# Projection stage of a transformer layer: one DMA for each stripe's x load, q store and k store, and for each v tile's store

## The diff under test

The four loads of a stripe of x become one. The eight q stores of a stripe become one, from a buffer that holds all eight tiles (two of `[128, 4096]` in place of two of `[128, 512]`); k is treated in the same way. The eight v stores of each 128 rows become one. The bytes, the destinations and the order in the queues stay.

```diff
@@ -150,7 +150,7 @@
             wcast = [SBA(f"wcast{i}", [128, HF], BF16) for i in range(2)]
             xnat = [SBA(f"xnat{i}", [128, 4 * E], F32) for i in range(2)]
             xtf_b = [SBA(f"xtf_b{i}", [128, 512], F32) for i in range(2)]
-            q_b = [SBA(f"q_b{i}", [128, 512], BF16) for i in range(2)]
+            q_b = [SBA(f"q_b{i}", [128, S], BF16) for i in range(2)]
             v_b = [SBA(f"v_b{i}", [128, E], BF16) for i in range(2)]
             brow = SBA("brow", [128, HF], F32)
 
@@ -252,11 +252,11 @@
                 tr.wait("sp", pe, stripe_pe_done[buf])
                 v_xld = 0
                 if "L" in sparts:
-                    for j in range(4):
-                        v_xld = tr.op("sp", lambda e, stp=stp, j=j, b=buf: e.dma_start(
-                            xnat[b][:, j * E:(j + 1) * E],
-                            x_d[stp * 512 + j * 128: stp * 512 + (j + 1) * 128, :]),
-                            sem=f"s_x{buf}", n=16)
+                    v_xld = tr.op("sp", lambda e, stp=stp, b=buf: e.dma_start(
+                        bass.AP(xnat[b], 0, [[4 * E, 128], [E, 4], [1, E]]),
+                        bass.AP(x_d.tensor, stp * 512 * E,
+                                [[E, 128], [128 * E, 4], [1, E]])),
+                        sem=f"s_x{buf}", n=16)
                 tr.wait("pe", f"s_x{buf}", v_xld)
                 for ec in range(NEC if "T" in sparts else 0):
                     tb = ec % 2
@@ -300,6 +300,10 @@
                         tr.wait("pe", "g_wc", v_wc)
                         tr.wait("pe", "g_bv", v_bv)
                     tr.wait("pe", dve, v_xtbf_l[stp])
+                sb_big = q_b[stp % 2]
+                if sub4 >= "b":
+                    tr.wait("dve", f"s_qk{stp % 2}", qk_buf_free[stp % 2])
+                vv = 0
                 for fc in range(NEC if sub4 >= "b" else 0):
                     qb = fc % 2
                     tr.wait("pe", dve, psq_free[qb])
@@ -312,15 +316,18 @@
                             start=(cc == 0), stop=(cc == NEC - 1))
                         v_mm = tr.op("pe", fn, sem=(pe if cc == NEC - 1 else None))
                     tr.wait("dve", pe, v_mm)
-                    tr.wait("dve", f"s_qk{qb}", qk_buf_free[qb])
-                    vv = tr.op("dve", lambda e, fc=fc, qb=qb: e.tensor_scalar(
-                        q_b[qb][:], psq[qb][:], bq_pp[:, fc:fc + 1], None, ALU.add),
-                        sem=dve)
+                    vv = tr.op("dve", lambda e, fc=fc, qb=qb, sb_big=sb_big: e.tensor_scalar(
+                        sb_big[:, fc * 512:(fc + 1) * 512], psq[qb][:],
+                        bq_pp[:, fc:fc + 1], None, ALU.add), sem=dve)
                     psq_free[qb] = vv
+                if sub4 >= "b":
                     tr.wait("sp", dve, vv)
-                    qk_buf_free[qb] = tr.op("sp", lambda e, fc=fc, stp=stp, qb=qb: e.dma_start(
-                        q_d[fc * 128:(fc + 1) * 128, stp * 512:(stp + 1) * 512],
-                        q_b[qb][:]), sem=f"s_qk{qb}", n=16)
+                    qk_buf_free[stp % 2] = tr.op(
+                        "sp", lambda e, stp=stp, sb_big=sb_big: e.dma_start(
+                            bass.AP(q_d.tensor, stp * 512,
+                                    [[S, 128], [128 * S, NEC], [1, 512]]),
+                            bass.AP(sb_big, 0, [[S, 128], [512, NEC], [1, 512]])),
+                        sem=f"s_qk{stp % 2}", n=16)
 
                 for j in range(4 if sub4 >= "c" else 0):
                     vb = j % 2
@@ -345,11 +352,11 @@
                         v_b[vb][:], psv[vb][:]), sem=dve)
                     psv_free[vb] = vv
                     tr.wait("gp", dve, vv)
-                    for p in range(NP):
-                        v_buf_free[vb] = tr.op("gp", lambda e, p=p, kc=kc, vb=vb: e.dma_start(
-                            bass.AP(v_d.tensor, (p * 128) * S + kc * 128,
-                                    [[S, 128], [1, 128]]),
-                            v_b[vb][:, p * 128:(p + 1) * 128]), sem=f"g_vst{vb}", n=16)
+                    v_buf_free[vb] = tr.op("gp", lambda e, kc=kc, vb=vb: e.dma_start(
+                        bass.AP(v_d.tensor, kc * 128,
+                                [[S, 128], [128 * S, NP], [1, 128]]),
+                        bass.AP(v_b[vb], 0, [[E, 128], [128, NP], [1, 128]])),
+                        sem=f"g_vst{vb}", n=16)
 
             nst_eff = nst if alvl >= 4 else 0
             for stp in range(nst_eff + 1):
@@ -408,16 +418,18 @@
                             start=(cc == 0), stop=(cc == NEC - 1))
                         v_mm = tr.op("pe", fn, sem=(pe if cc == NEC - 1 else None))
                     tr.wait("dve", pe, v_mm)
-                    tr.wait("dve", f"s_qk{qb}", qk_buf_free[qb])
-                    vv = tr.op("dve", lambda e, fc=fc, qb=qb: e.tensor_scalar(
-                        q_b[qb][:], psq[qb][:], bk_pp[:, fc:fc + 1],
+                    vv = tr.op("dve", lambda e, fc=fc, qb=qb, sb_big=sb_big: e.tensor_scalar(
+                        sb_big[:, fc * 512:(fc + 1) * 512], psq[qb][:],
+                        bk_pp[:, fc:fc + 1],
                         kap_pp[:, fc:fc + 1], ALU.add, ALU.subtract), sem=dve)
                     psq_free[qb] = vv
-                    tr.wait("sp", dve, vv)
-                    qk_buf_free[qb] = tr.op("sp", lambda e, fc=fc, stp=stp, qb=qb: e.dma_start(
-                        bass.AP(k_d.tensor, (fc * 128) * S + stp * 512,
-                                [[S, 128], [1, 512]]),
-                        q_b[qb][:]), sem=f"s_qk{qb}", n=16)
+                tr.wait("sp", dve, vv)
+                qk_buf_free[stp % 2] = tr.op(
+                    "sp", lambda e, stp=stp, sb_big=sb_big: e.dma_start(
+                        bass.AP(k_d.tensor, stp * 512,
+                                [[S, 128], [128 * S, NEC], [1, 512]]),
+                        bass.AP(sb_big, 0, [[S, 128], [512, NEC], [1, 512]])),
+                    sem=f"s_qk{stp % 2}", n=16)
 
             for _ in jobs_gen:
                 pass
```

## The computation

```
q = split(x @ Wq + bq); k = split(x @ Wk + bk); v = split(x @ Wv + bv)
pattern = einsum('bhid,bhjd->bhij', k, q) / sqrt(64)
prob = softmax(pattern, axis=-2)
out = einsum('bhis,bhid->bhsd', prob, v)
x = layernorm(x + concat(out) @ Wo + bo)
x = layernorm(x + gelu(x @ w1 + b1) @ w2 + b2)
```

## Where the time went without the edit

| | before |
|---|---|
| time, median of 3 runs (lowest to highest) | 4924.41 us (4847.04 to 5140.94) |
| time of the profiled execution | 4843.67 us |
| its span, slowest core | 4842.1 us |
| TensorE busy | 3630.2 us (75%) |
| ScalarE busy | 2267.8 us (47%) |
| VectorE busy | 1536.4 us (32%) |
| GpSimd busy | 300.6 us (6%) |
| mean granted TensorE clock, both dies | 0.900 |

### One profiled run, no edit

How to read it: one execution, slowest core, us unless ns; L and a number is a source line. 1 busy time by engine, 2 the same in 40 slices (tenths; PEclk the granted TensorE clock), 3 DMA queues, 4 the chain that set the end, 5 groups by cost and what they waited for, 6 DMA issues and landing times.

```text
span 4842.1 us, 58239 instructions; the slowest of 8 cores (4810.7 to 4842.1 us)
## 1 busy us (share of the span) xinstructions
PE 3630.2 (75%) x19264; PEld 1215.1 (25%) x19264; DVE 1536.4 (32%) x2006; ACT 2267.8 (47%) x2127; POOL 300.6 (6%) x568
## 2 busy tenths in 40 slices
PE   2345459777689778977897789778977896888766
PEld 1122123222123222322232223222222222222222
DVE  1232233211422342234223422242324232423243
ACT  0000000288555755575557555755575557555600
POOL 0112212000000000000000000000000000000000
PEclk9767669999899989999999899999998999999987
DMA  8543441211243224322432333133313422242143
GB/s 164 131 122 102 106 125 63 88 64 59 81 104 82 75 81 111 75 75 88 105 74 75 92 101 77 72 96 103 85 60 96 106 79 87 75 105 79 52 94 77
DMA packets 754060, 433.82 MB, mean 90 GB/s; under 512 B 685029, under 2 KB 701541, under 8 KB 736361
## 3 DMA queue, kind: packets, MB, share of 16 engines
q1 hardware_dynamic: 708890, 237.13, 19.7%
q0 software_dynamic: 44880, 192.98, 13.2%
HBM read 377.59 MB, written 77.59 MB: 94 GB/s over the span
## 4 chain that ended last, share of the span: by engine, by line
PE 54%; ACT 13%; DVE 13%; DMA 10%; issue 6%; POOL 3%; SPq 1%; DVEq 0%; ACTq 0%; POOLq 0%
PE ps_o L801 10%; ACT es_sb L791 10%; PE ps_s L778 9%; PE ps_d L813 6%; PE ps_w L647 5%; PE ps_g L691 5%; PE ps_w L691 5%; PE ps_g L647 4%; ACT h_sb L665 2%; PE psq L404 2%; DMA xnat<-x 2%; DMA wcast<-w 2%; POOL v_scr L349 2%; PE psq L308 2%; DVE r_sb L844 2%
## 5 line engine op out<-in xcount | busy, mean ns | idle before, releaser
L791 ACT ACTIVATE es_sb<-ps_s 128x1024 bf16<-128x1024 f32 x2048 | 2095.5, 1023 | 1314.7 <-PE ps_s L778 1159.9
L801 PE MATMUL ps_o<-es_sb,v_sb 128*64 128x512 bf16 x4096 | 858.8, 409 | 376.9 <-ACT es_sb L791 319.5
L778 PE MATMUL ps_s<-q_sb,k_sb 64*128 64x512 bf16 x4096 | 819.3, 402 | 105.6 <-DMA q_sb<-q_scr 87.8
L813 PE MATMUL ps_d<-es_sb,ones 128*64 128x512 bf16 x4096 | 839.6, 393 | 0.0
L801 PEld LDWEIGHTS ps_o<-es_sb,v_sb 128*64 128x64 bf16 x4096 | 257.6, 107 | 1026.2 <-issue 1023.3
L791 ACT ACT_TABLE_LOAD x15 | 19.2, 1283 | 961.1 <-PE ps_s L778 960.6
L778 PEld LDWEIGHTS ps_s<-q_sb,k_sb 64*128 64x128 bf16 x4096 | 192.7, 93 | 972.7 <-issue 972.7
L691 PE MATMUL ps_w<-h_sb,w_sb 128*128 128x512 bf16 x1024 | 262.1, 407 | 77.2 <-ACT h_sb L665 77.2
L842 DVE COPY dD_sb<-ps_d 128x512 f32<-128x512 f32 x64 | 44.3, 692 | 856.7 <-PE ps_d L813 852.6
L647 PE MATMUL ps_w<-h1b_sb,w_sb 128*128 128x512 bf16 x1024 | 264.0, 404 | 60.1 <-DVE h1b_sb L581 53.9
L266 PE MATMUL pst<-id_f,xnat 128*128 128x128 f32 x256 | 67.7, 427 | 311.4 <-DMA xnat<-x 255.0
(11 more groups left out here) (93 smaller groups left out, 2410.8 us busy)
## 6 DMA issues: line engine op xcount, KB each, us to landing
k_sb<-k_scr POOLq DMA_DIRECT2D x64, 1024.0 KB, 5.8
v_sb<-v_scr POOLq DMA_DIRECT2D x64, 1024.0 KB, 7.7
w_sb<-w_scr SPq DMA_DIRECT2D x256, 256.0 KB, 3.0
w_sb<-w_scr SPq DMA_DIRECT2D x128, 512.0 KB, 4.4
xnat<-x SPq DMA_DIRECT2D x32, 512.0 KB, 9.2
xt_f<-xtf_b SPq DMA_DIRECT2D x64, 256.0 KB, 2.1
w_scr<-wcast SPq DMA_DIRECT2D x64, 256.0 KB, 3.5
wo_sb<-wo_scr SPq DMA_DIRECT2D x64, 256.0 KB, 4.2
```

What stands on the lines that cost most here:

```text
L778: fn = lambda e, p=p, b=b, kc=kc, hh=hh: e.matmul(ps_s[kc % 2][:, hh * 512:(hh + 1) * 512], k_sb[b][hh * 64:(hh + 1) * 64, kc * 128:(kc + ...
L791: "act", lambda e, kc=kc, esb=esb: e.activation(es_sb[esb][:], ps_s[kc % 2][:], AF.Exp, scale=SCALE))
L801: tr.op("pe", lambda e, b=b, kc=kc, esb=esb, hh=hh: e.matmul(ps_o[hh * 64:(hh + 1) * 64, :], v_sb[b][:, kc * 128 + hh * 64: kc * 128 + (hh ...
L813: fn = lambda e, kc=kc, esb=esb, hh=hh: e.matmul(ps_d[hh * 64:(hh + 1) * 64, :], ones64[:], es_sb[esb][:, hh * 512:(hh + 1) * 512], start= ...
```

## Expected

The prediction took a chain of queue waits, no full engine, to bound the first 900 us; 70 + 30 + 4 - 4 = 100 us off the profiled 4843.67 us gave about 4745 us, range 4685 to 4825 us.

## Timing with the edit

Run time went down by 2.0%.

| | before | after |
|---|---|---|
| time, median of 10 runs each (lowest to highest) | 4885.45 us (4847.04 to 5140.94) | 4779.87 us (4744.62 to 5001.56) |
| ratio after / before, 95% interval | | 0.9795 (0.9781 to 0.9809) |
| the profiled execution | 4843.67 us | 4753.41 us |
| its span, slowest core | 4842.1 us | 4751.9 us |
| granted clock of TensorE over its 8 cores | 0.898 to 0.904 | 0.903 to 0.909 |

The medians hold runs in which the cores of one die were slowed; the ratio leaves those out, so it is the figure to go by. The change made the kernel 2.05% faster; the interval reaches from 1.9 to 2.2%, so whether it is over 2% is not settled. The last row shows where: attention starts 95.9 us earlier, and the spans differ by 90.2 us, so the gain lies in the projection stage.

What follows compares the result with a forecast made beforehand.

Steps and rivals of the forecast that it cites:

- 14 us a stripe, 70 us over five stripes: Projection stage: the next casts come at about 303 instead of 317.02, taking 14 us a stripe off the chain, 70 us in all.
- 9.8 us a stripe for the stop of TensorE: Before q matmuls: TensorE's idle time, 78.6 us in 8 waits, goes with the big q buffer, 9.8 us a stripe.
- About 4 us a stripe for the v stores: GpSimd's v store issue, 4.3 us per tile before: about 4 us less to do behind a stripe's last tile.
- 30 us in the first stretch: The first q stall, ended by the store at 186.19 and longer because w1 jobs are large, goes: 30 us more gained.
- 4 us for the last stripe: End of the projection stage: the last stripe gives about 4 us of gain.
- 4 us for the last k store: Before the second stage: the last k store, eight times as large, delays that stage by about 4 us.
- The x load "is bound by its bytes and stays": Load of x in each stripe: bound by its bytes, so merging its transfers changes nothing.
- The way to end slower: Large transfers spread worse, x loads cost 8 us more in 8 stripes, waits move: about 4910 us; slower by over 2%: 0.04.

## Looking back

### Why the prediction was right, and which of its terms were not

The main cause of the gain is the large q buffer. It lets TensorE compute all eight q tiles of a stripe while SyncE's queue is still held by the weight jobs' stores. With the large q buffers and their merged q and k stores alone, attention started at 842.1 us in place of 924.2, 82 of the 95.9 us that the whole change gained. With the merged v stores alone it started 18.5 us earlier.

- **The total.** 4745 us was forecast, 100 us off the profiled 4843.67 us. The profiled execution after took 4753.41 us, and the ratio is 0.9795 (0.9781 to 0.9809). The place was right too: 95.8 us come off before the first attention matmul on the two profiled cores.
- **14 us a stripe, 70 us over five stripes.** The forecast took 9.8 us for TensorE's stop and about 4 us for the v stores. A stripe took 90.5 us and came to 76.2 us: 14.3 us, 71.2 us in all (13.6 us a stripe in the median of the 8 cores). The sum held in part by luck: the next three points show a stop priced too high, a cost behind it not priced at all and v stores priced too high, and these errors cancel.
- **9.8 us a stripe for the stop of TensorE: wrong.** It was worked out as 78.6 us over 8 waits. One of the eight lasted 35.4 us, in the first stretch, which the forecast priced a second time. The stops of the five stripes are 10.74, 8.37, 7.03, 8.51 and 7.52 us, 8.4 us on average. The row of the waits of the kernel before, 0 to 900 us (total us, times, longest), has the outlier:

```profile
PE psq L308 <- DVE q_b L316: 78.6, 8, 35.4
```

- **What filled the gap was not priced: the clock.** The q matmuls behind each stop began at the lower clock. In the first of the five stripes the granted clock was 0.50 from 284.60 to 288.30, after 10.7 us of idleness, and so it was over the first 3.60 us behind each of the other four. The eight q tiles of a stripe were busy for 17.7 us there and take 15.5 us in one run. From the first to the last q matmul the five stripes took 26.9 us each before and 15.7 us after: 11.2 us, of which 8.4 are the stop and 2.8 the slower matmuls. With the large buffers alone the median stripe fell from 90.01 to 78.35 us, 11.7 us.
- **About 4 us a stripe for the v stores: nearly right alone, too much on top of q.** From the end of q to the next cast the first of these stripes went from 23.3 us (293.68 to 317.02) to 20.0 us (257.16 to 277.13). The reason is the one given: TensorE needs 4.3 us for a v tile and GpSimd's eight issues took 4.3 us, so only those behind the last tile were on the chain. Merging the v stores alone brought the median stripe from 90.01 to 86.69 us, 3.3 us, and attention forward by 18.5 us. With the rest of the change in place it was worth only 2.2 us a stripe (78.66 to 76.42) and 12.2 us at the start of attention. Most of the 107 us by which GpSimd's issue time fell had run while TensorE computed v anyway.
- **30 us in the first stretch, for the long first q stop beside the large w1 jobs: 23.6 us** up to the third x load (26.3 in the median of the 8 cores). The stop there was 35.4 us and went entirely. Part came back as a new wait: the first v store of that stripe took 11.45 us on the chain, and VectorE waited for such a store on seven of the eight cores (3.8 to 11.7 us). The x load before it landed 4.3 us later on the slowest core (136.91 against 132.58), 2.1 us in the median; why stays open.
- **4 us for the last stripe less 4 us for the last k store: 1.1 us measured from the last x load to attention** (3.3 us in the median of the 8 cores). The last k store lands in 4.44 us in place of 1.93 us, so that loss was 2.5 us, not 4.
- **The x load "is bound by its bytes and stays": it stays.** With x loaded in four transfers again, attention started at 824.2 us against 828.3, within the spread of the cores. That the bytes are the reason, no run shows.
- **The way to end slower** (large transfers that spread worse) did not come about, but its direction showed: with q and k stored in eight transfers from the large buffers, attention started 10.3 us earlier than with one, of which 2.5 us are the last k store and the rest is open. The number of transfers was not the cause of the gain.

The order of the queue and the latency of a store can be told apart. With the two small buffers kept and the q stores moved to ScalarE's idle queue, attention started 57.5 us earlier. The remaining 25 us to the large buffers go with the waits that stayed: TensorE still waited 23.4 us, since two tiles do not cover stores that took 3.9 to 5.6 us in the stripe looked at. The Trainium skill, "DMA: Bandwidth & Descriptors", section "Issuing engines are not separate DMA queues", says that issuing from several engines at once will only save the sequencer's time to initiate a DMA. This trace differs: what the second queue saved here was the program order's wait for other transfers, 57.5 us to the start of attention.

### What to carry to other kernels

Read a DMA queue as an engine with an order of its own: look for a store that is ready while its queue stands at another transfer's wait, and give its producer room for the whole stretch, or issue it elsewhere. Price a stall from its own occurrences in the stretch in question, never from a total over a count that includes an outlier, and add what TensorE's clock costs behind it. A large fall in one engine's busy time that matches the gain is no proof: undo that part alone.

### What the runs showed of the hardware

- An issue on GpSimd's queue took 0.540 us for a v store of 128 pieces and 0.898 us for one of 1024 pieces: eight times the pieces for 1.7 times the issue.
- A k store of 128 KB landed in 1.93 us and one of 1024 KB in 4.44 us at the end of the stage. The Trainium skill, "DMA: Bandwidth & Descriptors", section "Anatomy of one DMA — SWDGE (gpsimd) path", fits a DMA's time as 2.0 us plus its bytes over 436 GB/s, for the GpSimd path; an estimate by it is 4.4 us for 1024 KB and 2.3 us for 128 KB, and these stores, from SyncE's queue, agree to 0.4 us.
- A q store of 128 KB had a median of 1.9 us to its landing in the kernel before, where it went out behind the jobs' stores, and of 2.9 us from ScalarE's queue, where it ran beside them. From SyncE's queue, one at a time from the large buffers, it was 2.4 us. That the traffic beside it is the reason is likely, but no run changed it alone.
